# An order of its own for every engine's program, and the first group's rows transposed on TensorE

**Trace summary.** One profiled execution on the slowest core, in us unless ns is written; L12 is line 12 of the kernel. 1 busy time (PEld: TensorE's weight loads), 2 busy tenths in 40 slices (PEclk: granted clock), 3 DMA queues, 4 the chain that ended last, 5 costly groups with the idle time before them and its releaser, 6 DMA issues.

```text
span 293.5 us, 3936 instructions; the slowest of 8 cores (277.5 to 293.5 us)
## 1 busy us (share of the span) xinstructions
PE 248.4 (85%) x1356; PEld 156.4 (53%) x1356; DVE 214.8 (73%) x477; ACT 147.5 (50%) x245; POOL 128.2 (44%) x153
## 2 busy tenths in 40 slices
PE   4597596895994999999939999999999299969695
PEld 3473484761781447444428444466547288647452
DVE  2243895997987396943999798976768866994754
ACT  6004354763356655389363386861686817803210
POOL 1053260495246529168593236760454425525200
PEclk9999989997996899999986888888888678867688
DMA  6957970000035240503303207103045000001105
GB/s 104 273 182 181 309 277 0 0 3 0 3 53 161 32 114 0 120 25 71 71 0 58 90 0 170 47 0 71 2 94 192 2 1 1 0 2 71 73 4 213
DMA packets 11924, 22.54 MB, mean 77 GB/s; under 512 B 1152, under 2 KB 3712, under 8 KB 11648
## 3 DMA queue, kind: packets, MB, share of 16 engines
q1 hardware_dynamic: 11760, 22.28, 28.3%
q10 hardware_dynamic: 144, 0.01, 0.0%
HBM read 9.70 MB, written 4.19 MB: 47 GB/s over the span
## 4 chain that ended last, share of the span: by engine, by line
PE 43%; DVE 31%; DMA 10%; POOL 6%; issue 4%; SPq 3%; ACT 3%; DVEq 0%; ACTq 0%; POOLq 0%
PE psum L1086 25%; PE psum L1092 12%; DMA resid<-in_x 7%; DVE state L786 7%; DVE stats L670 5%; PE psum L1174 4%; POOL norm L358 4%; DVE prob L719 3%; DVE state L778 3%; SPq L292 2%; DVE resid L688 2%; DMA cols<-squares_b 2%; PE psum L1127 2%; POOL rstd L341 2%; DVE wxl L863 1%
## 5 line engine op out<-in xcount | busy, mean ns | idle before, releaser
L358 POOL TENSOR_SCALAR norm<-resid,neg_mean,rstd 128x512 f32<-128x512 f32 x48 | 48.5, 1044 | 1.6
L336 POOL TENSOR_SCALAR var_eps<-moments 128x4 f32<-128x4 f32 (+1 forms) x15 | 4.8, 318 | 88.0 <-DVE moments L675 87.6
L670 DVE BATCH_NORM_STATS2 stats<-resid 128x6 f32<-128x512 f32 x48 | 30.9, 678 | 9.7 <-DMA resid<-in_x 9.7
L1086 PE MATMUL psum<-n2h,wah 128*128 128x512 f16 (+1 forms) x80 | 27.9, 367 | 4.9 <-ACT n2h L487 4.2
L478 ACT ACTIVATE gate<-psum,scales 128x512 f32<-128x512 f32 x16 | 10.8, 685 | 42.1 <-PE psum L1092 42.1
L1086 PE MATMUL psum<-n2h,wxh 128*128 128x512 f16 (+1 forms) x80 | 28.6, 370 | 0.0
L1086 PE MATMUL psum<-n2h,wxl 128*128 128x512 f16 (+1 forms) x80 | 28.4, 368 | 0.0
L1086 PE MATMUL psum<-n2h,wal 128*128 128x512 f16 (+1 forms) x80 | 27.9, 367 | 0.0
L369 POOL TENSOR_TENSOR n2l<-cols,n2h 128x512 f16<-128x512 f32 (+1 forms) x20 | 19.3, 994 | 14.5 <-ACT n2h L487 10.6
L786 DVE TENSOR_TENSOR_SCAN state<-decay,carry,state 128x512 f32<-128x512 f32 (+1 forms) x16 | 25.2, 1634 | 0.0
L719 DVE SCALAR_TENSOR_TENSOR prob<-gate,prob 128x8 f32<-128x8 f32 (+5 forms) x100 | 22.3, 264 | 1.7
(11 more groups left out here) (134 smaller groups left out, 597.9 us busy)
## 6 DMA issues: line engine op xcount, KB each, us to landing
out_x<-resid SPq DMA_DIRECT2D x7, 512.0 KB, 3.0
resid<-in_x SPq DMA_DIRECT2D x3, 1024.0 KB, 17.7
cols<-squares_b SPq DMA_DIRECT2D x12, 256.0 KB, 4.7
norm<-squares SPq DMA_DIRECT2D x12, 256.0 KB, 4.7
norm<-squares SPq DMA_DIRECT2D x12, 128.0 KB, 2.6
norm<-in_w_q SPq DMA_DIRECT2D x2, 512.0 KB, 10.5
resid<-in_x SPq DMA_DIRECT2D x2, 512.0 KB, 7.8
norm<-in_w_out SPq DMA_DIRECT2D x2, 512.0 KB, 11.6
```

The lines of the kernel that those rows point to most:

```text
L358: nc.gpsimd.tensor_scalar(to, of, neg_mean[n][:, at:at + 1], rstd[n][:, at:at + 1], ALU.add, ALU.mult).then_inc(normed[n], 1)
L670: nc.vector.bn_stats(stats[n][:, at, :], resid[:, at, :]).then_inc(stat[n], 1)
L1086: nc.tensor.matmul(o, *pairs_[q], start=(q == 0), stop=False)
```

**Old kernel.**

| | before |
|---|---|
| time, median of 2 runs | 293.52 us (292.89 to 294.14) |
| profiled execution: its own time | 295.66 us |
| profiled execution: span of the slowest core | 293.5 us |
| spans of the eight cores | 277.5 to 293.5 us |
| granted clock, core with the shortest span / the slowest core | 0.939 / 0.867 |
| TensorE busy | 248.4 us (85%) |
| VectorE busy | 214.8 us (73%) |
| ScalarE busy | 147.5 us (50%) |
| GpSimd busy | 128.2 us (44%) |

**Reference program.**

```python
def ffn(x, Wq, routers, leaf_values, Wout_w, Wout_b):
    q = x @ Wq.T
    gate = sigmoid(q @ routers.T)            # 255 nodes
    leaf_prob = products of gate / 1 - gate along the 8 levels   # 256 leaves
    return (leaf_prob @ leaf_values) @ Wout_w.T + Wout_b

def attn(x, Wa, Wx, ba, bx, Lam):
    r, i = sigmoid(x @ Wa + ba), sigmoid(x @ Wx + bx)
    at = sigmoid(Lam) * exp(-r * log(8.0))
    bt = sqrt(1 - at * at) * (i * x)
    return y      # y[t] = at[t] * y[t-1] + bt[t], over the 2048 tokens

x = x + 0.5 * ffn(layernorm(x))      # stage 1
x = x + attn(layernorm(x))           # stage 2
x = x + 0.5 * ffn(layernorm(x))      # stage 3
```

**Change tried.** The `step` generators are gone. Every engine's program is written out as a list of calls, each for one tile or one chunk of 128 channels, in an order chosen for that engine; `ORDER` of TensorE is written out as well, and differs in places. The additions into `resid` and the statistics behind them are separate calls, as are the scale, the scan and the carry of the recurrence. The first group's rows of stage 1 go over TensorE (`first_rows`) into two PSUM banks instead of squares and moves; their split is done in two halves, and its low half by VectorE. The first logits are multiplied in another order (high by high, low by high, then high by low). The bias of the output is no longer broadcast to 128 partitions by a DMA and added by VectorE: it is a single row, loaded from ScalarE's queue, and enters the weight product as a matmul of one row. SyncE issues the loads of the groups' rows and of the gate weights without a move of squares between them.

```diff
-    DIRECT = {1: (1, 2), 2: (0,), 3: (LAST - 1, LAST)}
+    DIRECT = {1: (0, 1, 2), 2: (0,), 3: (LAST - 1, LAST)}
...
-    for s in range(3, GROUPS):
-        a, b, c, d, n = s, s - 1, s - 2, s - 3, s + 1
-        ORDER += [("ffn1", a), ("gates0", b), ("gates1", b), ("logits3", d), ("y", c), ("logits1", n),
-                  ("gates2", b), ("leaves3", d), ("gates3", b), ("leaves1", n), ("ffn3", d)]
...
+             ("gates0", 0), ("gates1", 0), ("leaves1", 1), ("ffn1", 1), ("rows1", 2), ("logits1", 2), ("gates2", 0),
+             ("gates3", 0), ("leaves1", 2), ("ffn1", 2), ("gates0", 1), ("gates1", 1), ("y", 0), ("gates2", 1),
+             ("logits1", 3), ("gates3", 1), ("leaves1", 3), ("ffn1", 3), ("gates0", 2), ("logits3", 0), ("gates1", 2),
+             ("y", 1), ("logits1", 4), ("gates2", 2), ("leaves3", 0), ("gates3", 2), ("leaves1", 4), ("ffn3", 0),
+             ("gates0", 3), ("ffn1", 4), ("gates1", 3), ("logits3", 1), ("y", 2), ("gates2", 3), ("leaves3", 1),
+             ("gates3", 3), ("ffn3", 1), ("decays", 4), ("y", 3), ("logits3", 2), ("inputs", 4), ("leaves3", 2),
...
         @block.sync
-            move_squares(1, 0)
-            sp.dma_start(bias_s, b_out.rearrange("(a d) -> a d", a=1).to_broadcast([P, D])).then_inc(loaded_bias, 16)
             load(1)
-            sp.dma_start(wx_s[:, :, :], w_x).then_inc(loaded_wx, 16)
-            sp.dma_start(wa_s[:, :, :], w_a).then_inc(loaded_wa, 16)
+            load_gates()
             load(2)
+            load(3)
+            move_squares(2, 1)
+            load(4)
...
         @block.scalar
+            act.dma_start(bias_row, b_out.rearrange("(a d) -> a d", a=1)).then_inc(loaded_bias, 16)
...
+            r_gate(1, 0)
+            columns_hi(1, 3)
+            r_gate(1, 1)
+            r_decay(1, 0)
+            r_decay(1, 1)
+            r_gate(1, 2)
+            r_square(1, 0)
+            i_gate(1, 0)
...
         @block.vector
-            weights_lo(W2_READY, [(w2l[:, :, :], w2_s, w2h[:, :, :], W_2)])
-            leaves1_lo(0)
-            set_scale(GATES_READY, GATE_COLS)
-            add_ffn1(0)
-            rows1_lo(1)
...
+            scale_input(2, 0)
+            scale_input(2, 1)
+            scan(2, 0)
+            gate_input(2, 3)
+            scale_input(2, 2)
+            scale_input(2, 3)
+            gate_input(3, 0)
+            add_ffn1(4, 0)
+            row_stats(2, 4, 0)
+            add_ffn1(4, 1)
+            row_stats(2, 4, 1)
+            row_moments(2, 4)
+            finish(0, 1)
+            for c in range(1, 4):
+                scan(2, c)
...
         @block.tensor
+            def first_rows():
+                pe.wait_ge(normed[1], SIZES[0])
+                for i, bank in enumerate(ROWS0_BANKS):
+                    take(bank, (n_lo[1], 2 * i + 2))
+                    for k in range(2 * i, 2 * i + 2):
+                        for t in range(SIZES[0]):
+                            last = nc.tensor.transpose(psum[:, bank, (k % 2 * SIZES[0] + t) * P:
+                                                            (k % 2 * SIZES[0] + t + 1) * P],
+                                                       norm[1][:, t, k * P:k * P + P], ident[:, :])
+                    last.then_inc(rows_t[1], 2)
...
+                        last = nc.tensor.matmul(psum[:, W2_BANKS[j], :], ones_row[:, :], bias_row,
+                                                start=False, stop=True)
...
             w1_products()
-            w2_products(0, (0, 1))
+            first_rows()
+            w2_products(0, (0,))
             peak_rows(W1_READY, W1_COL)
-            w2_products(0, (2,))
+            w2_products(0, (1,))
             spread_scales(W1_READY, W1_COL)
-            w2_products(0, (3,))
+            w2_products(0, (2, 3))
             w2_products(1, range(KD))
-            pe.wait_ge(w_lo, W1_READY)
...
+            first_logits()
+            keep_busy(KEEP_WARM)
```

More of the change, by code:

```diff
@@ L406, in _, with leaf_differences @@
-            steps(step)
+            def leaf_differences():
+                pool.wait_ge(loaded_leaves, 16)
+                nc.gpsimd.tensor_tensor(leaves_t[:, :, HALF:LEAVES], leaves_t[:, :, HALF:LEAVES],
+                                        leaves_t[:, :, 0:HALF], ALU.subtract).then_inc(differences, 1)
+            row_scales(1, 0)
+            normalise_row(1, 0, 0)
+            normalise_row(1, 0, 1)
+            leaf_differences()
+            row_scales(1, 1)
+            for t in range(4):
+                normalise_row(1, 1, t)
@@ new lines, in _ @@
+            row_scales(2, 0)
+            normalise_row(2, 0, 0)
+            normalise_row(2, 0, 1)
+            columns_lo(2, 0)
+            row_scales(1, 2)
+            for t in range(4):
+                normalise_row(1, 2, t)
+            row_scales(2, 1)
+            for t in range(4):
+                normalise_row(2, 1, t)
+            row_scales(1, 3)
+            for t in range(4):
+                normalise_row(1, 3, t)
+            columns_lo(2, 1)
+            row_scales(2, 2)
+            for t in range(4):
+                normalise_row(2, 2, t)
@@ new lines, in _ @@
+            columns_lo(1, 3)
+            row_scales(3, 0)
+            row_scales(1, 4)
+            normalise_row(3, 0, 0)
+            normalise_row(1, 4, 0)
+            normalise_row(3, 0, 1)
+            normalise_row(1, 4, 1)
+            columns_lo(2, 2)
+            columns_lo(3, 0)
+            row_scales(2, 3)
+            normalise_row(2, 3, 0)
+            normalise_row(2, 3, 1)
+            columns_lo(1, 4)
+            normalise_row(2, 3, 2)
+            normalise_row(2, 3, 3)
+            row_scales(3, 1)
@@ new lines, in _ @@
+            for t in range(4):
+                normalise_row(3, 1, t)
+            columns_lo(2, 3)
+            columns_lo(3, 1)
+            row_scales(2, 4)
+            normalise_row(2, 4, 0)
+            normalise_row(2, 4, 1)
+            row_scales(3, 2)
+            for t in range(4):
+                normalise_row(3, 2, t)
+            columns_lo(2, 4)
+            columns_lo(3, 2)
+            row_scales(3, 3)
+            for t in range(4):
+                normalise_row(3, 3, t)
+            columns_lo(3, 3)
@@ L639, in _ @@
-            steps(step)
+            rows_hi(2, 0)
+            tanh_1(1, 0)
+            tanh_1(1, 1)
+            i_gate(0, 0)
+            r_gate(0, 0)
+            gate_weights_hi(2)
+            leaves1_hi(1)
+            i_gate(0, 1)
+            r_gate(0, 1)
+            r_decay(0, 0)
+            rows_hi(1, 2)
+            r_square(0, 0)
+            gate_weights_hi(3)
+            r_decay(0, 1)
+            tanh_1(2, 0)
+            tanh_1(2, 1)
+            i_gate(0, 2)
+            r_gate(0, 2)
@@ new lines, in _ @@
+            r_gate(1, 2)
+            r_square(1, 0)
+            i_gate(1, 0)
+            r_rest(1, 0)
+            i_gate(1, 1)
+            i_gate(1, 2)
+            r_square(1, 1)
+            r_decay(1, 2)
+            tanh_1(3, 0)
+            tanh_1(3, 1)
+            r_square(1, 2)
+            r_rest(1, 1)
+            r_gate(1, 3)
+            r_rest(1, 2)
+            r_decay(1, 3)
+            r_square(1, 3)
+            leaves1_hi(3)
+            columns_hi(2, 2)
+            i_gate(1, 3)
@@ new lines, in _ @@
+            columns_hi(3, 0)
+            r_rest(1, 3)
+            roots(1)
+            i_gate(2, 0)
+            r_gate(2, 0)
+            columns_hi(1, 4)
+            r_decay(2, 0)
+            r_gate(2, 1)
+            r_square(2, 0)
+            tanh_3(0, 0)
+            i_gate(2, 1)
+            tanh_1(4, 0)
+            r_gate(2, 2)
+            r_decay(2, 1)
+            r_rest(2, 0)
+            r_square(2, 1)
+            leaves3_hi(0)
+            r_decay(2, 2)
+            r_square(2, 2)
@@ new lines, in _ @@
+            i_gate(2, 2)
+            r_rest(2, 1)
+            r_rest(2, 2)
+            r_gate(2, 3)
+            r_decay(2, 3)
+            r_square(2, 3)
+            columns_hi(2, 3)
+            r_rest(2, 3)
+            i_gate(2, 3)
+            leaves1_hi(4)
+            roots(2)
+            r_gate(3, 0)
+            i_gate(3, 0)
+            columns_hi(3, 1)
+            r_decay(3, 0)
+            i_gate(3, 1)
+            r_gate(3, 1)
+            tanh_3(1, 0)
+            r_square(3, 0)
@@ new lines, in _ @@
+            r_decay(3, 1)
+            tanh_3(1, 1)
+            r_square(3, 1)
+            r_rest(3, 0)
+            r_gate(3, 2)
+            r_rest(3, 1)
+            r_decay(3, 2)
+            leaves3_hi(1)
+            i_gate(3, 2)
+            r_square(3, 2)
+            r_rest(3, 2)
+            r_gate(3, 3)
+            r_decay(3, 3)
+            r_square(3, 3)
+            r_rest(3, 3)
+            i_gate(3, 3)
+            columns_hi(2, 4)
+            roots(3)
+            r_gate(4, 0)
@@ new lines, in _ @@
+            columns_hi(3, 2)
+            r_decay(4, 0)
+            r_gate(4, 1)
+            r_square(4, 0)
```

(229 more changed lines are left out.)

544 lines of the change are left out of this document (195 added, 349 removed), and 5 rows, old and new, of the table ORDER.

**Predicted.** The prediction took the kernel as bound by in-order engines feeding one another, and in its second half by TensorE. Savings of 4 + 6.5 + 3 = 13.5 us, less 2 us of queueing, gave 293.5 - 11.5 = 282 us, range 272 to 292.

**Effect.** The kernel now needs 7.0% less time.

| | before | after |
|---|---|---|
| time, median, same runs | 294.15 us (292.0 to 296.7, 10 runs) | 273.47 us (271.59 to 273.85, 11 runs) |
| ratio to before | | 0.930 (95% interval 0.924 to 0.935) |
| profiled execution: own time / span of the slowest core | 295.66 / 293.5 us | 271.28 / 269.2 us |
| TensorE busy / idle on the slowest core | 248.4 / 45.1 us | 247.5 / 21.7 us |

The change makes the kernel faster by 7.0%. Idle is the span less the busy time. On the slowest core TensorE is busy as long as before; 23.4 of the 24.3 us by which the span shrank are idle time. In every execution of these runs at least one pair of cores (0 and 1, 2 and 3, and so on) has a lower granted clock for most of the span, mostly beside pairs that have not, and the time is that of the cores at the lower clock.

A forecast was written before the change was run, and what follows sets the result against it.

The forecast's parts named there:

- What bounds the kernel: Whole kernel: in-order engines feeding one another, TensorE in the second half; winnable is TensorE's idle time caused by order, not data.
- Half of the 13.3 us of waits for the scans: TensorE before the transposes of y, three places: starting each scan once its chunk is scaled saves 6.5 us.
- 3 of the 7.5 us for the moved columns and the low leaf half: TensorE's waits for second group's moved columns (4.2 us) and a leaf's low half (3.3 us): carrying independent chunks ahead saves 3 us.
- 4 us from the start: Kernel start: dropping four moves and issuing the second group's load earlier saves 4 us.
- 2 us come back at the lower clock: Second half, reduced clock, TensorE full for long stretches: some 2 us of the gain return as queueing.
- The way to the other side: Three engines' hand-made orders make new head-of-line waits about as long; only part of the start's 4 us remains: 291 us.

**Why the prediction was right on the direction and small on the size.**

The main cause of the gain is the new orders of TensorE, VectorE and ScalarE behind the start, taken together. With these three put back and all else left as changed, the kernel took 297.4 us, beside 295.7 us for the kernel before on that chip: nothing of the gain was left. Which of the three counts most was not separated. With the new start alone it took 294.6 us. With GpSimd's order alone put back it took 278.9 us, some 5.5 us above the 273.5 us of the changed kernel. What the orders remove is TensorE's idle time: on the slowest core it fell from 45.1 to 21.7 us, at equal busy time (248.4 and 247.5 us).

The prediction said 282 us. 273.5 us were measured, a gain of 20 to 21 us where 11.5 was forecast. The direction was right, but that the number is as near as it is is luck in part, as two errors pull against each other: the gain on cores at the higher clock was put at less than half of what it is, and what the lower clock takes back at a fifth. The spans of the cores, over the executions whose cores are on record, show both. At the higher clock the kernel before took 279 to 280 us in the mean and the changed one 249: 30 us or 11%, where the prediction's terms add up to 13.5 us. At the lower clock it was 289 to 293 us and 270: some 20 us, so about 10 us came back, where the prediction had 2. Point by point:

- What bounds the kernel, TensorE's idle time where order and not data makes it wait: right on the slowest core, where 23.4 of the 24.3 us of the span are that. "Work that TensorE must do stays nearly the same" left out its clock. On a core at the higher clock nearly the same products took 222.4 us instead of 231.9, 9.6 of the 28.5 us that the core gained, as drops of the clock to 0.50 behind gaps became fewer; the mean granted clock rose from 0.939 to 0.992.
- Half of the 13.3 us of waits for the scans goes (6.5 us): too little. They fell to 1.8 us. It was taken for the work of starting each scan behind its own scale, and that was the smaller part: with all scans behind all scales again the wait was 5.1 us and the kernel 1.9 us slower. The larger part is what else VectorE had in front. In the trace of before, four final additions stand there from 216.9 to 222.4 us, three of which wait for TensorE. With these additions and the last group's transposes moved away, and nothing else changed, the wait fell to 4.6 us. The 512-column scans themselves also grew shorter, from 1.79 to 1.39 us in the mean.
- 3 of the 7.5 us for the moved columns and the low leaf half: too little, both waits are gone. Small waits that the sum left out shrank too, as the one for a leaf from 3.2 to 1.6 us.
- 4 us from the start: right where it was looked for, wrong as a term of the sum. The first leaf products come 6.4 us earlier, 4.1 of them without the difference in the weights' arrival. But in the time little of it is found. The start alone took 294.6 us beside 295.7 us, and in later runs its cores were 1.4 us (higher clock) and 2.2 us (lower clock) shorter than those of the kernel before. With the new orders it is worth 1.2 us by core spans, and 2 to 3 us by the executions without a pair at the lower clock (252.6 and 253.3 against 253.5 to 257.4 us).
- 2 us come back at the lower clock: far too little, about 10 us did. Gaps hide a lower clock: between 145 and 210 us in the kernel before, TensorE had no gap on a core that stood at 0.81 and 7 us of gaps on one at the higher clock. With fewer gaps to fill, more of the slower pace shows in the time. The lower clock also lasts longer: in the profiled execution it holds from 52 to about 210 us, in the one of before from about 99 us on one pair of cores and about 163 us on the other.
- The way to the other side, new waits at the head of the lists: it did not happen for the whole change, but for parts of it. With only two of VectorE's items moved, the waits for the scans fell from 13.3 to 4.6 us and a wait of 6.2 us for PSUM banks came in their place, with no gain in time (without a pair at the lower clock 285.6 and 285.7 us, beside 283.2 to 286.3). With GpSimd's list new and the other three old, TensorE waited 5.1 us for the low halves that GpSimd makes.

Whether the new start brings the lower clock is open. For it speaks that with the new orders and the old start no pair went down in eight executions on two chips (253.5 to 257.4 us and 254.0 to 262.9 us), while the changed kernel had one down in 14 of 14 executions of its first runs and in three of five in the runs that it shared with four of those eight; and that in the profiled executions with the new start that have a pair down, the first pair went to 0.81 between 50 and 56 us, in the one of before at about 99 us. Against it speaks that how often pairs go down differs between runs for one and the same kernel: the kernel before, with the old start, had one down in seven of seven, four of seven and two of seven executions. Three of five against none of four, the only comparison of the two in the same runs, can be chance. If it is not chance, the whole change with the start of before would be about 16 us faster in the median (255.8 against 271.9 us).

By what a pair goes down is open as well. In the profiled execution of the changed kernel the clock falls to 0.72 in the mean of 42 to 48 us on cores 1 and 2 alike, behind a gap of TensorE; it is back at 1.00 until about 52 us, while TensorE works without a gap on both, and then core 1 stays at 0.81, between its two levels of 1.2 and 2.4 GHz, to about 210 us, while core 2 stays at 1.00. So neither the drop nor the gapless stretch is enough. With the old start the drop comes earlier (0.84 in the mean of 36 to 42 us) and the stretch from 48 to 60 us has gaps (5.38 and 5.79 of 6 us busy). A kernel with the bias, the rows or the load order put back one at a time was not run.

The Trainium skill, "TensorE: Matmul & The Clock Gate", section "Seeing it yourself", says that a peak-current limit takes a die to 13/16 of the clock once three of its cores run dense matmuls, and holds it while the load lasts. By that rule the value agrees (0.81) and so does the holding; the traces differ in that pairs of cores go down and their neighbours on the die stay at 0.98 and more, and in that in the profiled executions with the new orders and the old start no pair went down although all eight cores ran matmuls as dense afterwards.

**What to carry to other kernels.**

Where TensorE waits for another in-order engine, look at what stands in front of the awaited item in that engine's list; a wait of that item on TensorE itself is the first to move, but see which PSUM banks its move keeps taken. Lists of engines that feed one another have to be changed together: two of VectorE's moves alone, or GpSimd's list without the other three, brought nothing, the whole 7%. And compare span and clock by core over several executions before a small difference is booked: here a pair at the lower clock costs the changed kernel 20 us, and the new start saves 1 to 3.

**What the runs showed of the hardware.**

- In the changed kernel the lower clock comes by pairs of cores and has two courses with nothing between them: 0.87 to 0.88 over the span and 268 to 272 us, or 0.98 to 0.99 and 245 to 256 us, in the same execution and with the same program.
- In the profiled executions the fall to 0.81 came shortly behind a drop to 0.50 and a return to 1.00: at 52 us behind a drop from 43 to 47 us in the changed kernel, at about 99 us behind one from 87 to 94 us in the kernel before. Other cores had the same drop and did not fall.
- VectorE's operations with two or more inputs in SBUF ran shorter after the change, those that read PSUM as long as before. Rows by shape, before:

```profile
L786 DVE TENSOR_TENSOR_SCAN state<-decay,carry,state 128x512 f32<-128x512 f32 x12 | 20.8, 1790 | 0.0
...
L688 DVE SCALAR_TENSOR_TENSOR resid<-psum,scales,resid 128x512 f32<-128x512 f32 x16 | 11.6, 742 | 3.5 <-PE psum L1092 3.5
...
L778 DVE TENSOR_TENSOR state<-cols,root 128x512 f32<-128x512 f32 x12 | 9.4, 843 | 0.0
```

and after:

```profile
L878 DVE TENSOR_TENSOR_SCAN state<-decay,carry,state 128x512 f32<-128x512 f32 x12 | 16.1, 1385 | 0.0
L782 DVE SCALAR_TENSOR_TENSOR resid<-psum,scales,resid 128x512 f32<-128x512 f32 x16 | 11.7, 740 | 3.0 <-PE psum L1314 2.7
...
L871 DVE TENSOR_TENSOR state<-cols,root 128x512 f32<-128x512 f32 x12 | 7.7, 679 | 0.8 <-ACT root L547 0.8
```

The scans went from 1790 to 1385 ns, the scales from 843 to 679 ns, the additions from PSUM from 742 to 740 ns. In all VectorE's busy time fell from 214.8 to 196.7 us. It stayed at 196.1 us with GpSimd's old order and rose to 211.6 us with the other three old, so it is the three lists that decide it. The Trainium skill, "SBUF — State Buffer", section "SBUF: two separate sides", says that a VectorE operation with two SBUF inputs and a GpSimd operation that reads SBUF lock each other out for a whole instruction. Which operations grew shorter agrees with that, and so do single scans. In the kernel before, three of GpSimd's subtractions, a scan beside them and a scan behind them:

```profile
225.19 5.67 POOL L369 TENSOR_TENSOR n3l<-norm,n3h 128x512 f16<-128x512 f32 x3
...
227.80 2.11 DVE L786 TENSOR_TENSOR_SCAN state<-decay,carry,state 128x512 f32<-128x512 f32 x1
...
231.87 1.25 DVE L786 TENSOR_TENSOR_SCAN state<-decay,carry,state 128x512 f32<-128x512 f32 x1
```

On the slowest cores before and after, a 512-column scan with nothing of GpSimd's beside it took 1.25 to 1.28 us, and every scan of 2.1 us or more had GpSimd's two-input subtraction of 512 columns (n3l) beside it. Before, this was so for seven of twelve such scans; after, for one, and one more took 1.83 us. With an operation of GpSimd's on small tiles beside it a scan kept its 1.25 us. So with the new lists of the three engines fewer scans fall together with n3l; no run took the overlap away by itself.
